# A decoder block with a routed feed-forward part: smaller lots of row transfers, dispatch tables laid over partitions, row operations moved to ScalarE, and a down projection in chunks of 128, 128, 128 and 64 rows

**Profile.** How to read it: one execution, slowest core, us unless ns; L and a number is a source line. 1 busy time by engine, 2 the same in 40 slices (tenths; PEclk the granted TensorE clock), 3 DMA queues, 4 the chain that set the end, 5 groups by cost and what they waited for, 6 DMA issues and landing times.

```text
span 420.8 us, 8034 instructions
## 1 busy us (share of the span) xinstructions
PE 366.0 (87%) x2193; PEld 298.3 (71%) x2193; DVE 270.7 (64%) x811; ACT 222.9 (53%) x492; POOL 207.0 (49%) x214
## 2 busy tenths in 40 slices
PE   4499999999998993988677698999999999999960
PEld 3276657677766771757566688999999999999950
DVE  0233234744569643686589988888888888888842
ACT  1343686868684765366444434555555555555510
POOL 1131454542433778345732656777433333339880
PEclk9889999999999998899699989999999999999985
DMA  8902323320200111003101213243211111236724
GB/s 246 267 11 67 97 75 107 105 78 29 82 26 5 50 59 45 27 13 95 53 19 34 64 50 111 78 116 89 72 52 53 52 52 50 61 94 188 245 76 156
DMA packets 31720, 34.18 MB, mean 81 GB/s; under 512 B 5072, under 2 KB 24656, under 8 KB 31680
## 3 DMA queue, kind: packets, MB, share of 16 engines
q1 hardware_dynamic: 27360, 24.76, 20.8%
q0 software_dynamic: 4320, 8.92, 6.2%
HBM read 21.66 MB, written 12.01 MB: 80 GB/s over the span
## 4 chain that ended last, share of the span: by engine, by line
PE 55%; DVE 14%; POOL 13%; issue 8%; ACT 4%; DMA 4%; SPq 0%; POOLq 0%; DVEq 0%; ACTq 0%
PE s L400 22%; PE o_acc L417 8%; PE gb L611 6%; POOL hrows L1263 4%; PE gb L613 3%; POOL yrows L1329 3%; PE vb L608 2%; PE tb L608 2%; POOL xa L1320 2%; DMA hk<-yrows 2%; PE ab L608 2%; POOL xa L1323 2%; PE vb L481 1%; PE o_acc L585 1%; ACT raw L701 1%
## 5 line engine op out<-in xcount | busy, mean ns | idle before, releaser
L1329 POOL DMA_INDIRECT yrows<-ysb,xT_s x71 | 68.4, 963 | 76.8 <-DVE ysb L1140 70.1
L611 PE MATMUL gb<-w,turned_hi 112*128 x284 | 90.5, 367 | 1.4 <-DVE ysb L1140 1.4
L1263 POOL DMA_INDIRECT hrows<-hk,pos x64 | 62.8, 981 | 20.1 <-issue 18.6
L400 PE MATMUL s<-w_hi,hT_hi 128*128 x142 | 62.9, 443 | 4.4 <-DVE hT_lo L1128 4.4
L417 PE MATMUL o_acc<-shared,vN_s 128*128 128x512 f32 x128 | 66.3, 609 | 0.2 <-ACT shared L668 0.2
L668 ACT ACTIVATE shared<-s 128x512 f32<-128x512 f32 x64 | 37.5, 596 | 51.7 <-PE s L400 51.6
L613 PE MATMUL gb<-w,turned_lo 112*128 x284 | 64.1, 226 | 0.0
L611 PEld LDWEIGHTS gb<-w,turned_hi 112*128 112x128 f32 x284 | 56.3, 198 | 6.2 <-issue 1.9
L613 PEld LDWEIGHTS gb<-w,turned_lo 112*128 112x128 f32 x284 | 55.1, 194 | 0.0
L1123 DVE SCALAR_TENSOR_TENSOR shared<-silu,xT_s,s 128x448 f32<-128x448 f32 x71 | 48.2, 679 | 7.8 <-PE s L400 2.7
L400 PE MATMUL s<-w_hi,hT_lo 128*128 x142 | 52.9, 372 | 0.0
(11 more groups left out here) (195 smaller groups left out, 799.9 us busy)
## 6 DMA issues: line engine op xcount, KB each, us to landing
xT_s<-hrows SPq DMA_DIRECT2D x71, 65.0 KB, 1.8
hk<-yrows SPq DMA_DIRECT2D x8, 512.0 KB, 4.4
w_raw<-w13T SPq DMA_DIRECT2D x8, 448.0 KB, 3.7
xT_s<-xT SPq DMA_DIRECT2D x8, 256.0 KB, 4.5
out<-xa SPq DMA_DIRECT2D x8, 256.0 KB, 2.5
w_raw<-w2T SPq DMA_DIRECT2D x8, 224.0 KB, 4.3
cT<-ctxT SPq DMA_DIRECT2D x8, 154.0 KB, 3.2
yrows<-ysb,xT_s POOLq DMA_INDIRECT x71, 2.3
```

What stands on the lines that cost most here:

```text
L400: mm = nc.tensor.matmul(dst, left[a], right[b], start=(k == 0), stop=(k == 2))
L611: nc.tensor.matmul(gbank[:, 0:2 * P], aT_hi[:, u, c, :], w2_2[:, bass.ds(at_c, 2 * P)], start=(c == 0), stop=False)
L1263: G.indirect_dma_start(hrows, bass.IndirectOffsetOnAxis(pos[k][:, t:t + 1], 0), kept[:, t // GT % HB, t % GT, k, :], None).then_inc(sent[t ...
L1329: G.indirect_dma_start(yrows, bass.IndirectOffsetOnAxis(hrow[:, m % RING, D:D + 1].bitcast(U32), 0), ysb[:, m % FU, :], None).then_inc(y_f ...
```

**Starting point.**

| | before |
|---|---|
| median of 3 runs | 422.95 us (422.34 to 424.02) |
| the profiled execution, its time / its span | 422.56 us / 420.8 us |
| TensorE busy in the span | 366.0 us (87%) |
| VectorE / ScalarE / GpSimd busy | 270.7 / 222.9 / 207.0 us |
| span 120-160 us: TensorE busy | 38.45 of 40 us |
| span 160-170 us: TensorE busy, granted clock | 2.54 of 10 us, 0.74 |
| span 190-240 us: TensorE / VectorE busy | 38.41 / 38.93 of 50 us |
| span 300-360 us: TensorE / VectorE / ScalarE busy | 60.00 / 49.94 / 32.43 of 60 us |
| there, the subtraction for the low half (L1134, 112 x 512) | 0.691 us each |
| there, the cast for the high half (L790, 112 x 512) | 0.587 us each |

**Computes.**

```python
def bank(q, k, v):                       # k, v: 1024 x 128
    s = einsum('btd,nd->btn', q, k)
    return einsum('btn,no->bto', gelu(s / norm(s) * sqrt(1024)), v)

def cross(query, ctx, Wq, bq, Wk, bk, Wv, bv):
    q, k, v = query @ Wq.T + bq, ctx @ Wk.T + bk, ctx @ Wv.T + bv
    return softmax(q @ k.T) @ v

def ffn(x, rms_weight, gate_w, w1, w2, w3):   # E = 8 experts, I = 448, top 2
    h = rms_weight * (x * rsqrt(mean(x * x) + 1e-6))
    top_w, top_i = top_k(softmax(h @ gate_w.T), 2)
    cw = weights of the two, normalised to sum 1, at their experts
    eo[e] = (silu(h @ w1[e].T) * (h @ w3[e].T)) @ w2[e].T
    return x + sum_e cw[e] * eo[e]

x = x + bank(layernorm(x), k, v)
x = x + cross(layernorm(x), ctx, ...)
x = x + ffn(layernorm(x), ...)
```

**Change tried.** Six things are changed together. (1) GpSimd's lots of row transfers in the last attention iterations become (5), (1, 4, 5), (1, 3, 5) instead of (6), (6, 6, 6), (5), and the second round's rows follow later. (2) The tables that give each tile's expert and row address are computed with one tile per partition and one column per stage, instead of all tiles along the free axis of every partition. (3) The normed rows of the last two groups are written by ScalarE instead of VectorE, and their places among the tiles move. (4) The zeroing of the pad rows moves from GpSimd to ScalarE. (5) The inner width of 448 is cut in chunks of 128, 128, 128 and 64 instead of four of 112. (6) In the last chunk the high half (64 partitions) and the low half (64 partitions) of the activations lie one above the other, against the last 64 rows of w2 held twice, with zeros under the low part of w2; one product takes the place of two there, 7 for a tile instead of 8. The casts and subtractions of a tile, and GpSimd's for w2, become two instructions each.

```diff
-    IC = w2T.shape[0]
-    NI = I // IC
+    NI = -(-I // P)
+    IW = NI - 1
+    IL = I - IW * P
...
+        def listed(table, n):
+
+            q = sum(n >= start for start in STARTS) - 1
+            return table[n - STARTS[q]:n - STARTS[q] + 1, q:q + 1]
...
             def write_nulls():
 
-                sp.wait_ge(s["nulls_made"], 2)
+                sp.wait_ge(s["nulls_made"], 1)
...
                 for c in range(NI):
                     if there(m):
-                        t = nc.tensor.transpose(act_bank(m)[0:IC, c * P:(c + 1) * P], act_s[:, m % FU, c * IC:(c + 1) * IC], ident[:])
+                        width = P if c < IW else IL
+                        t = nc.tensor.transpose(act_bank(m)[0:width, c * P:(c + 1) * P], act_s[:, m % FU, c * P:c * P + width], ident[:])
                     if there(d):
                         at_c = e * (NI * 2 * P) + c * 2 * P
-                        nc.tensor.matmul(gbank[:, 0:2 * P], aT_hi[:, u, c, :], w2_2[:, bass.ds(at_c, 2 * P)],
-                                         start=(c == 0), stop=False)
-                        mm = nc.tensor.matmul(gbank[:, 0:P], aT_lo[:, u, c, :], w2_2[:, bass.ds(at_c, P)],
-                                              start=False, stop=(c == NI - 1))
+                        mm = nc.tensor.matmul(gbank[:, 0:2 * P], turned_hi[:, u, c * P:(c + 1) * P], w2_2[:, bass.ds(at_c, 2 * P)],
+                                              start=(c == 0), stop=(c == IW))
+                        if c < IW:
+                            nc.tensor.matmul(gbank[:, 0:P], turned_lo[:, u, c * P:(c + 1) * P], w2_2[:, bass.ds(at_c, P)],
+                                             start=False, stop=False)
...
+            def rows3(g):
+
+                act.wait_ge(s["z_terms"], g + 1)
+                act.wait_ge(sent[g - HB], SENT)
+                for j in range(GT):
+                    h = nc.scalar.activation(kept[:, g % HB, j, :, 0:D], spread(xa[:, g * GT + j, :], 1, 2), ACT.Identity,
+                                             scale=both3[:, j:j + 1], bias=h_shift[:, j:j + 1])
+                h.then_inc(s["h0_ready"], 1)
...
+            def zero_pads(_):
+
+                act.wait_ge(s["lg_done"], NG)
+                act.wait_ge(s["bn3"], NG)
+                nc.scalar.activation(stream[:, 0:E * R], ones[:, 0:1].broadcast_to([P, E * R]), ACT.Copy,
+                                     scale=0.0).then_inc(s["nulls_zeroed"], 1)
...
             def act_hi(n):
                 act.wait_ge(s["aT_done"], n + 1)
                 wait(act, s["y_done"], n - LAG + 1)
-                nc.scalar.copy(aT_hi[:, n % FU, :, :], act_bank(n)[0:IC, :].rearrange("p (c t) -> p c t", c=NI)).then_inc(s["aT_hi_ready"], 1)
+                nc.scalar.copy(turned_hi[:, n % FU, 0:IW * P], act_bank(n)[:, 0:IW * P])
+                nc.scalar.copy(turned_hi[0:IL, n % FU, IW * P:NI * P], act_bank(n)[0:IL, IW * P:NI * P]).then_inc(s["aT_hi_ready"], 1)
 
             for step, g in ((copy_pT, prev), (keys, last), (key_bias, last)):
                 step(g)
             rows_hi(0)
-            for step, g in ((keep_x2, prev), (exps, last), (values, last), (residual, prev - 1)):
+            for step, g in ((keep_x2, prev), (exps, last), (values, last)):
                 step(g)
 
             places = {0: [(copy_pT, last)],
-                      3: [(residual, prev)],
+                      1: [(residual, prev - 1)],
+                      3: [(rows3, prev)],
                       5: [(keep_x2, last)],
-                      12: [(shares, 2)],
-                      14: [(residual, last)]}
+                      7: [(residual, prev)],
+                      10: [(rows3, last)],
+                      13: [(shares, 2)],
+                      15: [(residual, last)],
+                      18: [(zero_pads, 0)]}
...
+            def terms3(g):
+                dve.wait_ge(s["r3_ready"], g + 1)
+                wait(dve, s["z_done"], g - 1)
+                wait(dve, s["h0_ready"], g)
+                V.tensor_scalar(z_scale[:, g % 2, :], rstd3, 1.0, None, ALU.add)
+                V.tensor_copy(both[:, g * GT:(g + 1) * GT], both3)
+                V.scalar_tensor_tensor(out=h_shift[:], in0=mv3[:, :, 0], scalar=-1.0, in1=both3, op0=ALU.mult, op1=ALU.mult)
+                V.scalar_tensor_tensor(out=z_shift[:, g % 2, :], in0=mv3[:, :, 0], scalar=-1.0, in1=rstd3,
+                                       op0=ALU.mult, op1=ALU.mult).then_inc(s["z_terms"], 1)
+
             def rows3(g):
-                dve.wait_ge(s["r3_ready"], g + 1)
-                wait(dve, s["z_done"], g)
-                V.tensor_scalar(z_scale[:], rstd3, 1.0, None, ALU.add)
-                V.tensor_copy(both[:, g * GT:(g + 1) * GT], both3)
-                V.scalar_tensor_tensor(out=z_shift[:], in0=mv3[:, :, 0], scalar=-1.0, in1=rstd3,
-                                       op0=ALU.mult, op1=ALU.mult).then_inc(s["z_terms"], 1)
+                terms3(g)
...
-            def stage_owner(q):
-
-                K, marks = COUNTS[q], 2 * E if q == 2 else E - 1
-                link(V.tensor_tensor(past[:, 0:K, 0:marks], spread(starts[:, 1:marks + 1], 1, K), spread(tile_no[:, 0:K], 2, marks), ALU.is_le))
-                link(V.tensor_reduce(owner[:, 0:K], past[:, 0:K, 0:marks], AX.X, ALU.add))
-                at = slice(STARTS[q], STARTS[q] + K)
+            def stage_table(q):
+
+                marks = 2 * E if q == 2 else E - 1
+                link(V.tensor_scalar(past[:, 0:marks], starts[:, 1:marks + 1], slot[:], None, ALU.is_le))
+                V.tensor_reduce(owner[:], past[:, 0:marks], AX.X, ALU.add)
+                link(V.tensor_tensor(steps_past[:, 0:marks], past[:, 0:marks], step_to[:, 0:marks], ALU.mult))
+                link(V.tensor_reduce(moved[:], steps_past[:, 0:marks], AX.X, ALU.add))
                 if q == 2:
-                    link(V.tensor_scalar(wrap[:, 0:K], owner[:, 0:K], float(E), float(-E), ALU.is_ge, ALU.mult))
-                    link(V.tensor_tensor(owner[:, 0:K], owner[:, 0:K], wrap[:, 0:K], ALU.add))
-                    link(V.tensor_scalar(expert[:, at], owner[:, 0:K], float(E - 1), None, ALU.min))
-                else:
-                    link(V.tensor_copy(expert[:, at], owner[:, 0:K]))
-
-            def stage_rows(q):
-
-                K, marks = COUNTS[q], 2 * E if q == 2 else E - 1
-                link(V.tensor_tensor(past[:, 0:K, 0:marks], past[:, 0:K, 0:marks], spread(step_to[:, 0:marks], 1, K), ALU.mult))
-                link(V.tensor_reduce(moved[:, 0:K], past[:, 0:K, 0:marks], AX.X, ALU.add))
-                link(V.scalar_tensor_tensor(out=moved[:, 0:K], in0=moved[:, 0:K], scalar=base[:, 0:1], in1=tile_no[:, 0:K], op0=ALU.add, op1=ALU.add))
-                link(V.tensor_copy(tile_at[:, STARTS[q]:STARTS[q] + K], moved[:, 0:K]))
+                    link(V.tensor_scalar(wrap[:], owner[:], float(E), float(-E), ALU.is_ge, ALU.mult))
+                    link(V.tensor_tensor(owner[:], owner[:], wrap[:], ALU.add))
+                V.tensor_scalar(expert[:, q:q + 1], owner[:], float(E - 1), None, ALU.min)
+                link(V.tensor_scalar(tile_at[:, q:q + 1], moved[:], base[:, 0:1], slot[:], ALU.add, ALU.add))
                 dve.sem_inc(s["stage_ready"], 1)
...
                     if step is copy_logits and i == 5:
                         stage_parts(0)
-                        stage_owner(0)
                     if step is copy_logits and i == 6:
-                        stage_rows(0)
+                        stage_table(0)
                         stage_taken(0)
                     if step is copy_logits and i == 7:
                         stage_parts(1)
-                        stage_owner(1)
...
             def act_lo(n):
 
                 dve.wait_ge(s["aT_hi_ready"], n + 1)
-                V.tensor_tensor(aT_lo[:, n % FU, :, :], act_bank(n)[0:IC, :].rearrange("p (c t) -> p c t", c=NI),
-                                aT_hi[:, n % FU, :, :].bitcast(F32), ALU.subtract).then_inc(s["aT_ready"], 1)
+                V.tensor_tensor(turned_lo[:, n % FU, 0:IW * P], act_bank(n)[:, 0:IW * P],
+                                turned_hi[:, n % FU, 0:IW * P].bitcast(F32), ALU.subtract)
+                V.tensor_tensor(turned_hi[IL:P, n % FU, IW * P:NI * P], act_bank(n)[0:IL, IW * P:NI * P],
+                                turned_hi[0:IL, n % FU, IW * P:NI * P].bitcast(F32), ALU.subtract).then_inc(s["aT_ready"], 1)
...
-            for step, g in ((sums, last), (norm3, prev), (rows3, prev)):
+            for step, g in ((norm3, prev), (sums, last), (terms3, prev)):
                 step(g)
 
-            places = {1: [(stage_rows, 1)],
+            places = {1: [(stage_table, 1)],
                       2: [(copy_logits, prev)],
                       3: [(add_attn, last)],
                       5: [(norm3, last)],
                       6: [(copy_logits, last)],
                       7: [(choose_first, 2)],
```

(94 more changed lines are left out.)

**Estimate beforehand.** Different engines bound different stretches: TensorE stalled behind GpSimd in attention, VectorE bound the first fourteen tiles, TensorE the steady ones. 6 + 1 - 1.5 + 3 - 2 + 3.3 - 0.5 = 9.3 us: 422.95 to 413.5 us, range 407 to 419.5.

**Effect.** New time over old: 0.9603, so faster.

The changed kernel takes 406.02 us (median, 405.86 to 406.79) against 422.78 us for the kernel before beside it: a ratio of 0.9603, with a 95% interval of 0.9579 to 0.9627. The profiled execution has a span of 405.1 us, before 420.8.

A forecast was written before the change was run, and what follows sets the result against it.

The forecast's parts named there:

- the lots: Last attention iterations: GpSimd's smaller lots bring two powers some 7 us earlier, saving 6 us of TensorE's 7.46 us stall.
- the removed product: Steady tiles, down projection: one of four low products goes, 0.06 us times about 55 tiles, 3.3 us saved.
- slow transposes: Right behind TensorE's stall in the last attention iterations: 1 us saved.
- late rows: Round 0 ends its rows one iteration later, which may hold the expert part's first loads by 1.5 us.
- The turn and the first tiles: Turn to the expert part: rows moved to ScalarE and narrow tables save 3 us; split subtraction costs 2 us.
- The worry that ScalarE's queue would give it back: First tiles: ScalarE's queue must carry the moved rows; new ScalarE waits there were part of the slower case.
- The cost of the split cast and subtraction: First fourteen tiles, bound by VectorE: the split subtraction costs an estimated 0.15 us more in each, 2 us back.
- that narrow call: Steady tiles: the second subtraction takes about half of VectorE's free 0.29 us, so TensorE should narrowly stay the bound.
- The end: Last tiles: GpSimd's row writes and sums keep the same pace as the tiles, so 0.5 us is taken off.
- The way to the other side: Split costs 0.3 us more per tile, steady tile grows 0.15 us, 9 us over 60 tiles: 425.5 us; slower 0.06.

**Why the prediction had the right direction but too small a gain.**

The forecast was 9.3 us, from 422.95 to 413.5 us, in a range down to 407; measured were 16.8 us, 422.78 to 406.02. No single cause holds the gain. The largest measured part is the size of GpSimd's lots of row transfers, which had held up the small terms that TensorE's work waits for: with lots of six put back alone the kernel took 411.62 us, and 6.2 us of the gain were lost. The other three parts are nearly as large: 5.3 us for the rows of the last two norms on ScalarE and their order, 5.1 us for the new chunks of the down projection with one product less, 4.1 us for the narrow tables, each by undoing it alone (410.57, 410.48 and 409.39 us). Each figure is uncertain by 2 to 3 us, so their order is not settled. The forecast priced the lots about right, the turn to the tiles far too low, and the removed product at half. By the landmarks of the two traces the gain was 8.8 us up to the last sum of the attention part (forecast 7), 3.1 from there to tile 12 (forecast half a us lost) and 5.2 from tile 12 to tile 56 (forecast 0.06 us for each of 44 tiles, 2.6); 1.4 us were lost behind it.

- **The lots (forecast 6 us of stall and 1 us of slow transposes behind it, less 1.5 us for late rows): right, and slightly low.** TensorE waited 7.46 us for work that stood behind a GpSimd power, which stood behind six transfers of 1.26 us. In the changed kernel the wait is 0.84 us, and the sum of the attention's last group starts 8.8 us earlier (189.7 to 180.9), 1 us of it gained before the stall. The lots alone make 8.3 of it: with them put back that sum starts at 189.2. The slow part was real: from the sum of group 6 to that of group 7 it took 21.3 us before, 20.1 after, and 21.2 with the old lots put back. In the windows view of 160 to 180 us the granted clock was 0.83 before and 1.00 after, as an average of 2.4 GHz and the lower level of 1.2 GHz that the wait had brought; the four transposes behind it fell from 1.11 to 0.63 us. The give-back was real too, and not steady: the first tile's load holds TensorE for 1.47 us in the changed kernel's trace, where 1.5 was forecast, but for 0 to 0.4 us in the traces of three of the five other kernels with small lots.

- **The turn and the first tiles (forecast 3 us gained for rows and tables, 2 us lost to the split subtraction, and the 1.5 us for late rows falls there too, so half a us lost in sum): wrong, and the largest miss.** From the last sum of the attention part to the sum of y of tile 12 the kernel took 260.20 - 189.70 = 70.5 us before and 248.24 - 180.87 = 67.4 after: 3.1 us gained. The step that failed is the 3 us for rows and tables together. Only the 1.51 us of row operations was read from the trace and something added for the tables. With the normed rows back on VectorE, and the third norm and the residual rows at their old places, alone, from the last sum of the attention part to the first sum of y took 30.25 us (181.62 to 211.87) against 25.48 (180.87 to 206.35), 4.8 us more, and the kernel lost 5.3 us: with the third norm ahead of the softmax's sums its terms start at 192.89 and not at 195.59 us (0.7 of this difference is older than the turn), on top of the rows that leave. With the wide tables alone, the stretch from tile 0 to tile 12 took 3.1 us more (44.99 against 41.89), behind four operations of 0.78 to 0.79 us on 608 columns, and the kernel lost 4.1 us. Both causes could be read in the trace of the kernel before: there too the terms came behind the sums (201.35 behind 197.39 us), and the first wide operation stands at 246.62 us with 0.78 us. The worry that ScalarE's queue would give it back was misplaced: it carries four rows in 2.08 us, and TensorE waits for it 0.86 and 0.56 us in that stretch.

- **The cost of the split cast and subtraction (forecast 0.15 us a tile, 2 us in the first fourteen): right per tile, not seen in sum.** 0.56 + 0.28 us replace 0.69. With the old chunks alone, tile 0 to tile 12 took 42.06 us against 41.89, so undoing the split gave nothing back there. The forecast had called VectorE the bound of these tiles; in the kernel before it was busy for 38.93 of the 50 us from 190 to 240, and TensorE for 38.41. In the steady tiles it costs nothing, since TensorE is the bound; that narrow call held.

- **The removed product (forecast 0.06 us a tile, 3.3 us): the mechanism was right, the size was half.** The steady tile went from 2.579 to 2.461 us, 0.118 less, and back to 2.583 with the old chunks alone. The forecast took the distance from the start of the low product to the start of the next transpose, 0.06 us, for its price. But the weight loads alone (PEld), in a steady tile of the kernel before, come at this pace:

```profile
331.02 0.19 PEld L611 LDWEIGHTS gb<-w,turned_hi 112*128 112x128 f32 x1
331.13 0.19 PEld L613 LDWEIGHTS gb<-w,turned_lo 112*128 112x128 f32 x1
331.26 0.13 PEld L608 LDWEIGHTS tb<-ident,shared 128*112 128x112 f32 x1
331.31 0.20 PEld L611 LDWEIGHTS gb<-w,turned_hi 112*128 112x128 f32 x1
```

  A chunk has three loads and lasts 331.31 - 331.02 = 0.29 us, 0.10 us for each. Two runs tell one product more, with its load, from columns. One more product of only 8 columns, with weights of its own, made the tile 2.581 us, 0.120 longer; 128 more columns in a product that was there already made it 2.506, only 0.045 longer. So a short product is paid for together with the load of its weights, at 0.12 us, and the price hardly depends on its columns. The trace of the kernel before had shown it already: eight products of 8 columns in the router, as the trace counts them, each with a load of 128 columns, take 137.71 - 136.90 = 0.81 us, 0.10 us each. TensorE, 136 to 142 us:

```profile
136.90 0.95 PE L496 MATMUL qb<-gwc_s,stream 128*128 128x8 f32 x8
137.71 1.96 PE L417 MATMUL o_acc<-shared,vN_s 128*128 128x512 f32 x4
```

  Whether the load sets this price or a fixed cost of every product does is not told apart: no run gave a short product weights that were loaded already. The Trainium skill, on the page "TensorE: Matmul & The Clock Gate", section "LDWEIGHTS (loading the stationary operand)", gives the columns loaded, over 1.2, in ns, and says that the rows of the contraction do not count; for 128 columns that is an estimate of 107 ns. The trace agrees on the columns: with the 8-column product, loads of 128 columns start 0.11 us apart. On the rows no run speaks alone: a chunk of 128 rows lasts 0.31 us and one of 112 rows 0.29 to 0.30, but its turn also loads 128 columns in place of 112.

- **The end (forecast 0.5 us off): too small, and its mechanism is not the one at work.** From the issue of the first load of results to the end of the span it takes 45.9 us before (374.91 to 420.8) and 47.2 after (357.95 to 405.1), 1.3 us given back. That load waits for tile 54, and behind it both kernels are held by GpSimd's twelve sums, which alternate with row writes at about 2.47 us for the two: from the start of the first sum to that of the last 27.6 us before (378.87 to 406.48) and 28.2 after (362.70 to 390.88). So what the last sixteen tiles save, about 1.9 us at 0.118 each, does not reach the end. The 1.3 us are something else: the first results land 0.8 us later after their issue (4.75 against 3.96 us to the first sum), and one row write takes 7.63 us to land in place of 2.3, which holds VectorE for 2.79 us and GpSimd behind it. The forecast had looked at the pace of GpSimd against that of the tiles, and that does not decide it: with the old lots alone, at the same 2.46 us a tile, this stretch takes 46.0 us (363.51 to 409.5), and with the old chunks alone, at 2.58 us, it takes 47.45 (362.05 to 409.5). Why that write is slow was not tested.

- **The way to the other side (0.3 us more per tile from the split, and a steady tile 0.15 us longer) did not come.** VectorE is busy 17.92 of 20 us in the steady stretch. The cast's second part (0.26 us, to 300.44) does come into its way, as VectorE's subtraction starts right behind it at 300.47, but the 0.1 us that VectorE stands there fit into its free time.

Four things remain open. The sum of the parts exceeds the whole by 3.9 us, which is within the noise; whether parts overlap was not tried in pairs. Why the first tile's load is late in some traces and not in others, and why one row write near the end takes three times as long as others, no run isolates. And the zeroing of the pad rows on ScalarE was not tried by itself.

**What to carry to other kernels.**

A stall of the bounding engine costs its length and the slow work behind it (here 7.5 us of wait and about 1.1 us of work at a lower clock), though not all of that comes back when the rows leave later for it (6.2 us did). A queue of asynchronous transfers on the engine that also computes small terms is a place to look for it: cut the lots so that each term is reached before it is asked for. In a run of short products, count the products, each with its load of weights, and not the columns, and take their price from the time that such a run takes in all and not from the distance of two starts. Where a chain waits for two results of one engine, compute first the one that still has another engine's step behind it (here this was tried only together with the moved rows). And price every part of a change from its own rows, also those that look like tidying.

**What the runs showed of the hardware.**

A TensorE product of 8 columns with its own weights costs 0.120 us in a run of short products, as much as one of 128 columns (0.118 us), while 128 more columns in a product of 256 cost 0.045 us.

Near the end one row write of GpSimd landed 6.8 to 8.2 us after its issue in six of the seven traces of the changed kernel and its variants, and VectorE was held for 1.7 to 2.8 us; most other row writes in the chains that ended last take 2.2 to 2.4 us. In the kernel before and in the variant with the 8-column product no row write held VectorE there. It falls where the loads of results are under way; no run isolated the cause.

In the kernel before, one VectorE operation on 8 columns took 1.64 us where its like takes 0.17; GpSimd's zeroing of 128 x 1040 elements ran beside its end. VectorE and GpSimd of the kernel before, 237 to 240 us:

```profile
237.38 0.17 DVE L1010 TENSOR_SCALAR full_i<-count_i 128x8 int32<-128x8 int32 x1
...
238.00 1.64 DVE L1010 TENSOR_SCALAR full_i<-count_i 128x8 int32<-128x8 int32 x1
...
238.62 0.99 POOL L1305 MEMSET stream<- 128x1040 f32 x1
```

In the changed kernel, where ScalarE does the zeroing in 1.07 us, the same operation (at 228.03 us) took 0.17. That the two engines hold each other there is what the two records suggest; no run isolated it.
